# Products with V in two halves, and a re-ordered start and end of the attention loop

**Profiler page.** How to read it: one execution, slowest core, us unless ns; L and a number is a source line. 1 busy time by engine, 2 the same in 40 slices (tenths; PEclk the granted TensorE clock), 3 DMA queues, 4 the chain that set the end, 5 groups by cost and what they waited for, 6 DMA issues and landing times.

```text
span 732.4 us, 10328 instructions
## 1 busy us (share of the span) xinstructions
PE 668.0 (91%) x3580; PEld 391.9 (54%) x3580; DVE 588.4 (80%) x799; ACT 387.5 (53%) x736; POOL 183.4 (25%) x179
## 2 busy tenths in 40 slices
PE   2897999999999997999999999999999999899786
PEld 2785888778888883333333333333333333345565
DVE  6899777428767788779999999999999998763984
ACT  2341332102331243078878788888878888474242
POOL 2524232103221133012040130404022030130564
PEclk9999999999999996699999999999999999997969
DMA  8613443103000239801111101111110110000002
GB/s 312 148 31 84 130 116 108 63 1 115 29 1 1 70 83 166 95 22 35 31 47 27 43 9 43 33 31 47 27 43 11 45 31 10 16 17 1 0 30 86
DMA packets 23687, 41.01 MB, mean 56 GB/s; under 512 B 7488, under 2 KB 8832, under 8 KB 23128
## 3 DMA queue, kind: packets, MB, share of 16 engines
q1 hardware_dynamic: 23640, 40.40, 21.9%
HBM read 25.42 MB, written 2.22 MB: 38 GB/s over the span
## 4 chain that ended last, share of the span: by engine, by line
PE 54%; DVE 20%; ACT 10%; issue 9%; DMA 3%; POOL 3%; SPq 0%; POOLq 0%; DVEq 0%; ACTq 0%
PE PS L1568 15%; PE PS L1555 14%; ACT sb_PR L864 8%; PE PS L1404 5%; PE PS L1405 5%; PE PS L1406 5%; DVE sb_MX L1165 4%; PE PS L1512 3%; PE PS L1536 2%; DVE sb_XN L987 2%; DMA sb_QS<-sb_MT 2%; DVE sb_N L1032 1%; DVE sb_HF L1085 1%; DVE sb_UU L1079 1%; ACT sb_HH L736 1%
## 5 line engine op out<-in xcount | busy, mean ns | idle before, releaser
L1165 DVE TENSOR_REDUCE sb_MX<-PS 128x1 f32<-128x1024 f32 x256 | 300.6, 1217 | 36.3 <-PE PS L1536 35.7
L864 ACT ACTIVATE sb_PR<-PS 128x512 f32<-128x512 f32 x512 | 265.8, 605 | 61.5 <-PE PS L1555 60.7
L1536 PE MATMUL PS<-sb_KS,sb_QS 48*128 48x512 f32 x448 | 172.9, 463 | 0.6
L1555 PE MATMUL PS<-sb_QS,sb_KS 50*128 50x512 f32 x448 | 158.9, 444 | 16.0 <-ACT sb_PR L864 4.3
L1555 PEld LDWEIGHTS PS<-sb_QS,sb_KS 50*128 50x128 f32 x448 | 71.7, 184 | 135.9 <-ACT sb_PR L864 111.9
L1568 PE MATMUL PS<-sb_PR,sb_VS 128*32 128x512 f32 x1024 | 138.6, 614 | 1.7 <-ACT sb_OT L871 0.6
L1536 PEld LDWEIGHTS PS<-sb_KS,sb_QS 48*128 48x128 f32 x448 | 73.6, 184 | 7.5 <-DVE sb_MX L1165 2.9
L1404 PE MATMUL PS<-sb_XNH,sb_WH 128*128 128x512 f32 x176 | 69.7, 396 | 2.5 <-DVE sb_XNL L997 1.6
L1405 PE MATMUL PS<-sb_XNL,sb_WH 128*128 128x512 f32 x176 | 69.1, 393 | 0.0
L1406 PE MATMUL PS<-sb_XNH,sb_WL 128*128 128x512 f32 x176 | 69.0, 392 | 0.0
L489 POOL TENSOR_TENSOR sb_RSTD<-sb_MV,sb_NHALF 128x1 f32<-128x1 f32 (+2 forms) x26 | 15.3, 589 | 112.5 <-DVE sb_MV L1242 41.4
(11 more groups left out here) (195 smaller groups left out, 999.8 us busy)
## 6 DMA issues: line engine op xcount, KB each, us to landing
sb_QS<-sb_QP SPq DMA_DIRECT2D x96, 64.0 KB, 2.2
sb_P<-in_p SPq DMA_DIRECT2D x22, 256.0 KB, 2.8
sb_S<-in_s SPq DMA_DIRECT2D x22, 256.0 KB, 4.1
sb_KS<-sb_KP SPq DMA_DIRECT2D x6, 512.0 KB, 18.3
sb_S<-in_s SPq DMA_DIRECT2D x44, 64.0 KB, 2.2
sb_X<-in_x SPq DMA_DIRECT2D x4, 512.0 KB, 8.9
out<-sb_ZO SPq DMA_DIRECT2D x8, 256.0 KB, 2.0
sb_NUM<-sb_OT SPq DMA_DIRECT2D x60, 32.0 KB
```

The costliest lines, as they stand in the source:

```text
L864: act.activation(PR[:, s % 2, j], PS[:, key_bank(key_turn(U, s, j))], ACT.Exp, scale=float(HD) ** -0.5).then_inc(sem("exp_done"), 1)
L1165: dve.tensor_reduce(MX[:, par, i % LANES, i // LANES:i // LANES + 1], PS[:, b:b + 2], mybir.AxisListType.XY, ALU.max).then_inc(sem("max_do ...
L1536: ins = pe.matmul(PS[:, b + c], QS[at:at + SROWS, slot, j, P * qt:P * qt + P], keys(n // MAXT if isinstance(n, int) else None, g)[at:at + ...
L1555: pe.matmul(PS[:, key_bank(turn)], keys(U, U & (KVH - 1))[at:at + MROWS, P * s:P * s + P], QS[at:at + MROWS, U & (RING - 1), HEAD_AT[j] // ...
```

**Starting point.**

| what | value |
| --- | --- |
| median of 3 runs | 734.82 us (732.36 to 738.57) |
| the profiled execution: its time, its span | 734.32 us, 732.4 us |
| busy, TensorE / VectorE / ScalarE / GpSimd | 668.0 / 588.4 / 387.5 / 183.4 us |
| attention loop, first to last columns | about 311 to 660 us of the span |
| chain that ended last, products with V (L1568) | 15% of the span |
| chain that ended last, columns (L1555) | 14% |
| chain that ended last, exponentials (L864) | 8% |
| chain that ended last, maxima (L1165) | 4% |

**Computes.**

```python
q = bitnet_linear(hidden_states, q_weight, q_scale)   # sign weights, scaled, nan_to_num(+-1e6)
k = bitnet_linear(hidden_states, k_weight, k_scale)
v = bitnet_linear(hidden_states, v_weight, v_scale)
scores = jnp.einsum('bhqd,bhkd->bhqk', q, k) / np.sqrt(HEAD_DIM)
attn = jax.nn.softmax(scores, axis=-1)
out = jnp.einsum('bhqk,bhkd->bhqd', attn, v)
return bitnet_linear(out, o_weight, o_scale)           # needs mean(|o_weight|) per output
```

**Patch.**

1. Each product with V (but in unit 0) is made in two halves of 256 queries. The first half stands after the second columns of a step (after the third in step 0), the second half where the whole product stood. The output of a finished unit is copied after the last exponential of step 0 instead of the first of step 1.
2. Next queries: the test for finite values moves from VectorE to GpSimd, and the replacing copy of VectorE is made in two halves; ScalarE takes its part in step 1 of the next unit.
3. Start: the constant ones go to KF and KN ahead of the long loads of KS; ScalarE's own queue sends the first maxima; the row scores no longer wait for all projections to be copied; the sums of |o_weight| are one product with ones on the sum of four parts that GpSimd adds up, where there were four products.
4. End: the maxima of the last unit are turned one step sooner, and SyncE sends them before it publishes the inverses of the pair before.

```diff
-            for dst in (KF, KN): ...            # after load_ks()
-            sp.wait_ge(sem("mt_done"), 1)
-            load_maxima(0, 0)
...
+            load_ones(KF)
             load_qs(1, 1)
...
             load_group(KN, 1, "kn_loaded")
+            load_ones(KN)
             load_ks()
...
             collect(UNITS - 3, 1, PAIRS - 2, 1)
+            ahead(UNITS - 2, PAIRS - 1, (UNITS - 2) % RING, False)
             publish(PAIRS - 2, 1)
-            ahead(UNITS - 2, PAIRS - 1, (UNITS - 2) % RING, False)
...
             def next_q(i):
                 pool.tensor_copy(YC[:], YQ[:, i]).then_inc(sem("yc_done"), 1)
...
                 guard(YC[:])
+                pool.tensor_scalar(FIN[:], YC[:], 0.0, 0.0, ALU.mult, ALU.add).then_inc(sem("guard_step"), 1)
...
+            for n, (a, b) in enumerate(((0, 1), (2, 3), (0, 2))):
...
+                pool.tensor_tensor(RAWO[:, a], RAWO[:, a], RAWO[:, b], ALU.add).then_inc(sem("abso_done"), 1)
...
             maxima(0, 0)
+            act.wait_ge(sem("mt_done"), 1)
+            for a in range(LANES):
+                act.dma_start(f32(QS[LANE * a + SROWS:LANE * a + MROWS, 0]).rearrange("p h (q c) -> p (h q) c", c=P),
+                              MT[MAXT * a:MAXT * a + MAXT, 0]).then_inc(sem("m_loaded"), 16)
...
-                        if s == 1 and j == 0 and not first:
+                        if s == 0 and j == REP - 1 and not first:
...
-            def which_finite(q): ...            # VectorE tensor_scalar into FIN
-            def keep_finite(): ...              # VectorE copy_predicated of 512
+            def replace(half):
+                cs = slice(DIM // 2 * half, DIM // 2 * half + DIM // 2)
+                dve.copy_predicated(YC[:, cs], FIN[:, cs].bitcast(I32), YP[:, 0, cs]).then_inc(sem("finite_done"), 1)
...
+            def weigh(U, par, s, first, blocks, b):
+                if b == 0:
+                    pe.wait_ge(sem("exp_done"), U * (TT * REP) + REP * (s + 1))
+                    if s == 0:
+                        pe.wait_ge(sem("vs_done"), U + 1)
+                        if not first:
+                            pe.wait_ge(sem("ot_done"), U)
+                qs = slice(DIM // blocks * b, DIM // blocks * (b + 1))
                 for j in range(REP):
                     at = 32 * HEAD_AT[j]
-                    ins = pe.matmul(PS[at:at + 32, 6], VS[:, par, s], PR[:, s % 2, j], start=(s == 0),
-                                    stop=(s == TT - 1), tile_position=(0, at))
-                ins.then_inc(sem("pv_done"), 1)
+                    ins = pe.matmul(PS[at:at + 32, 6, qs], VS[:, par, s], PR[:, s % 2, j, qs],
+                                    start=(s == 0 and b == 0), stop=(s == TT - 1 and b == blocks - 1),
+                                    skip_group_check=blocks > 1, tile_position=(0, at))
+                if b == blocks - 1:
+                    ins.then_inc(sem("pv_done"), 1)
...
                 if (U, s) == (UNITS - 2, 4):
+                    maxima(U + 1, 1)
                     output_early(0)
...
-                    if s == CHAIN and left >= MAXT:
+                    if s == CHAIN and left == 2 * MAXT:
                         maxima(U + 1, 1 - par)
+                    blocks = 1 if first else 2
                     cols(0)
                     rows(0, 0)
                     rows(0, 1)
                     cols(1)
+                    if blocks == 2 and s > 0:
+                        weigh(U, par, s, first, blocks, 0)
                     cols(2)
                     rows(1, 0)
+                    if blocks == 2 and s == 0:
+                        weigh(U, par, s, first, blocks, 0)
                     cols(3)
                     rows(1, 1)
-                    weigh(U, par, s, first)
+                    weigh(U, par, s, first, blocks, blocks - 1)
...
-            pe.wait_ge(sem("ys_done"), len(PROJ))
             pe.wait_ge(sem("qs_loaded"), QS_SEM)
...
-                if n >= MAXT and n % 2 == 0: ...  # four products ONES x RAWO[:, k] into bank 6
                 if n == MAXT + 1:
+                    pe.wait_ge(sem("ys_done"), len(PROJ))
                     maxima(0, 0)
+                if n == MAXT + 4:
+                    pe.wait_ge(sem("abso_done"), 4)
+                    pe.matmul(PS[:, 6], ONES[:], RAWO[:, 0], start=True, stop=True).then_inc(sem("abso_sums"), 1)
```

More of the change, by code:

```diff
@@ L312, in _ @@
             sp.dma_start(X[:, 0:2], A["x"][:, 0:2]).then_inc(sem("x_loaded0"), 16)
-            sp.dma_start(BLK[:], A["blk"]).then_inc(sem("blk_loaded"), 16)
-            sp.dma_start(ID[:], A["ident"]).then_inc(sem("id_loaded"), 16)
+            sp.dma_start(BLK[:], A["blk"]).then_inc(sem("squares_loaded"), 16)
+            sp.dma_start(ID[:], A["ident"]).then_inc(sem("squares_loaded"), 16)
             sp.dma_start(W0[:], A["w0"]).then_inc(sem("w0_loaded"), 16)
@@ L437, in _, with load_ones @@
                 load_group(KF, 0, "kf_loaded", (part,))
+            def load_ones(dst):
+                for a in range(LANES):
+                    at = LANE * a + SROWS
+                    sp.dma_start(f32(dst[at:at + MROWS - SROWS]).rearrange("p (x c) -> p x c", c=P),
+                                 ONES[0:2 * TT]).then_inc(sem("ks_ones"), 16)
+            load_ones(KF)
             load_qs(1, 1)
@@ L524, in _, with rest @@
                 rstd(slice(t, t + 1), 3 + TT + t)
-            def rest(u, b, dst):
+            def rest(u, y, dst):
                 pool.wait_ge(sem("part_hi"), u + 1)
-                pool.tensor_tensor(dst[1], YP[:, b], f32(dst[0]), ALU.subtract).then_inc(sem("split_done"), 1)
+                pool.tensor_tensor(dst[1], y, f32(dst[0]), ALU.subtract).then_inc(sem("split_done"), 1)
             for u, (kind, c) in enumerate(EARLY):
@@ L537, in _ @@
                 else:
-                    rest(u, u % 2, [KP[:, e, c] if kind == "k" else QP[:, e] for e in range(2)])
+                    rest(u, YP[:, u % 2], [KP[:, e, c] if kind == "k" else QP[:, e] for e in range(2)])
                     pool.wait_ge(sem("split_done"), u + 1)
@@ L587, in next_q @@
                 pool.tensor_copy(YC[:], YQ[:, i]).then_inc(sem("yc_done"), 1)
-                pool.wait_ge(sem("yc_done"), i)
-                pool.sem_inc(sem("yc_ready"), 1)
+                pool.wait_ge(sem("yc_done"), i * 2 - 1)
+                pool.sem_inc(sem("yc_done"), 1)
                 guard(YC[:])
-                pool.wait_ge(sem("guard_step"), i * 2)
+                pool.tensor_scalar(FIN[:], YC[:], 0.0, 0.0, ALU.mult, ALU.add).then_inc(sem("guard_step"), 1)
+                pool.wait_ge(sem("guard_step"), i * 3)
                 pool.tensor_tensor(YP[:, 0], YP[:, 0], YN[:], ALU.add).then_inc(sem("guarded"), 1)
-                rest(i + (len(EARLY) - 1), 0, [QP[:, e] for e in range(2)])
+                rest(i + (len(EARLY) - 1), YC[:], [QP[:, e] for e in range(2)])
                 pool.wait_ge(sem("split_done"), i + len(EARLY))
@@ L601, in _ @@
             group_v(1, 1, 1, True)
+            pool.wait_ge(sem("abso_done"), 1)
+            for n, (a, b) in enumerate(((0, 1), (2, 3), (0, 2))):
+                if n == 2:
+                    pool.wait_ge(sem("abso_done"), 3)
+                pool.tensor_tensor(RAWO[:, a], RAWO[:, a], RAWO[:, b], ALU.add).then_inc(sem("abso_done"), 1)
             scaled_output()
@@ L769, in take, with high_part @@
                                    scale=SQK[:, col:col + 1]).then_inc(sem("ys_done"), 1)
-            def high_part(b, dst):
-                act.activation(dst, YP[:, b], ACT.Copy).then_inc(sem("part_hi"), 1)
+            def high_part(y, dst):
+                act.activation(dst, y, ACT.Copy).then_inc(sem("part_hi"), 1)
             for t in range(TT - 1):
@@ L789, in _ @@
                 else:
-                    high_part(u % 2, KP[:, 0, c] if kind == "k" else QP[:, 0])
+                    high_part(YP[:, u % 2], KP[:, 0, c] if kind == "k" else QP[:, 0])
             act.wait_ge(sem("wo_loaded"), 16)
@@ L805, in _ @@
             act.wait_ge(sem("qs_loaded"), 2 * QS_SEM)
-            act.wait_ge(sem("finite_done"), 1 + len(EARLY))
-            high_part(0, QP[:, 0])
+            act.wait_ge(sem("finite_done"), len(EARLY) + 2)
+            high_part(YC[:], QP[:, 0])
             maxima(0, 0)
+            act.wait_ge(sem("mt_done"), 1)
+            for a in range(LANES):
+                act.dma_start(f32(QS[LANE * a + SROWS:LANE * a + MROWS, 0]).rearrange("p h (q c) -> p (h q) c", c=P),
+                              MT[MAXT * a:MAXT * a + MAXT, 0]).then_inc(sem("m_loaded"), 16)
             act.wait_ge(sem("abso_sums"), 1)
@@ L889, in attend @@
                         route_high(1)
-                    if s == 6 and q is not None:
+                    if s == 1 and q is not None:
                         act.wait_ge(sem("qs_loaded"), q * (2 * QS_SEM))
-                        act.wait_ge(sem("finite_done"), q + len(EARLY))
-                        high_part(0, QP[:, 0])
```

(21 more changed lines are left out.)

**After the run.** Slower: a run takes 4.8% more time than it did.

The changed kernel took 794.79 us in the median of four runs (766.71, 772.86, 816.71 and 836.04), the kernel before 734.22 us (732.36 to 738.57, four runs). The mean granted clock of TensorE falls with them: 0.897, 0.891, 0.832 and 0.805 in that order. The ratio, 1.048 with a 95% interval of 1.037 to 1.058, goes by the two fastest runs, as the other two lie over 1.5% above the fastest; the profile is of the run of 766.71 us.

What follows compares the result with a forecast made beforehand. The prediction took a TensorE-ScalarE ring to set the loop's pace, with VectorE the bound after the change. Gains of 13 us in 13 units, 4 us at the start and 2 us near the end gave 734.8 - 19 = 716 us, range 702 to 731.

Steps and rivals of the forecast that it cites:

- The ring between TensorE and ScalarE: Attention loop: a chain of waits of 2.6 us a step sets the pace; the change cuts it to some 2.1 us.
- VectorE as the next bound: Attention loop: two maxima a step (2 x 1.216 us) cap the gain near 1.45 us a unit; 1.0 us taken, 13 units.
- The step that failed: Query work in the loop: moving the finite test to GpSimd lowers VectorE's bound a little; no separate size given.
- The prediction's rival for the slower side: Loop: a half product costs nearly 0.8 us instead of 0.5 us, starving VectorE; about 743 us, chance of slower 0.08.
- The start: Start: three of four sum products leave TensorE's way, first maxima no longer ride behind the long loads; 4 us gained.
- The end: Near the end: the last maxima's transfer, on the chain with 2.79 us, leaves SyncE sooner; 2 us gained.

**Why the prediction was wrong.**

The prediction was 716 us (702 to 731), faster; the kernel took 766.71 us in the profiled execution and 794.79 us in the median.

**The main cause.** The attention loop has 16 units of 8 steps. The change lets ScalarE split the next queries, made for every second unit, in step 1 of a unit where it was step 6 of the unit before:

```diff
-                    if s == 6 and q is not None:
+                    if s == 1 and q is not None:
...
-                attend(U, U % 2, False, False, U // 2 + 2 if U % 2 and U < UNITS - 3 else None)
+                attend(U, U % 2, False, False, U // 2 + 1 if U % 2 == 0 else None)
```

SyncE issues its transfers in program order and waited 64.6 us in the loop for those queries, where it had been 16.7 us. Behind them stood the denominators of the finished unit (the sums by which its softmax divides). VectorE, in order as well, waited for these six times, 10.7 us in all, and took no maxima; each time TensorE ran out of freed banks for about 1 us, and behind each of these gaps its granted clock fell from 1.00 to 0.50 (2.4 to 1.2 GHz), some 75 us in all between 325 and 690 us. With ScalarE's part of the split put back to its former step, VectorE's part moved up to go with it and everything else as changed (below: early queries), the kernel took 727.34 us against 736.15 us for the kernel before, with the clock at 1.00 from 325 to 620 us. With the split left late and only the denominators sent ahead of the queries it took 729.84 us against 734.17 us.

**The size of it.** At clock 0.50 VectorE, which then waits for rows, was busy for 12.06 of 20.4 us (59%), against 95% with early queries. The 75 us at the low clock so cost about 75 x (1 - 0.59 / 0.95) = 28 us, and the waits 10.7 us: 39 us, where the spans with late and early queries differ by 764.9 - 724.7 = 40.2 us. These two shares are worked out from rows, not measured by a run of their own. What was run is the stop alone: a pause of 1.74 us of VectorE at the same six places, with early queries, gave gaps of TensorE of 0.70 to 1.10 us and, behind three of the six, the half clock. It cost 18.3 us of the span, and 20.4 us between the first and the last copy of a unit's output in the loop. The pauses are 10.5 us of that, and three stretches of some 10 us at the low clock come by the same price to 11 us more.

**The ring between TensorE and ScalarE: right. VectorE as the next bound: right in size, not shown as the cause.** The prediction said that half a product leaves a ring of waits of 2.6 us a step, that the ring so falls to 2.1 us, that VectorE with two maxima (2.43 us) becomes the bound, and took 1.0 us a unit for it. At full clock the step is 2.46 us, and no exponential stands in the chain of waits any more. With early queries, 13 units took 266.1 us instead of 277.2 us, 0.85 us each. The halves alone, put into the kernel before, took 266.4 us for these units and 730.18 us against 736.15 us in all. But the chain of the kernel after runs along TensorE alone, and in unit 14, when no row scores are left and VectorE takes no maxima, a step still takes 2.46 us, with the clock at 1.00 (start us, duration us, engine, line; L1557 are columns, L1572 half products):

```profile
660.28 0.66 PE PS L1557 x2
660.94 0.57 PE PS L1572 x8
661.51 0.66 PE PS L1557 x2
662.17 0.57 PE PS L1572 x8
```

So TensorE's own columns and products take as long as two maxima; the 2.1 us were too low, and which of the two engines holds the step is open. That the gain came out as forecast is in part luck.

**The step that failed: the query work was taken as relief for VectorE only.** The prediction said that moving the finite test to GpSimd lowers VectorE's bound a little, and stopped there. It did not ask what the later split holds up. The trace of before had the answer, in two lines of SyncE's queue and one of VectorE; the fourth line is SyncE's of the kernel after:

```profile
352.80 3.76 SPq L387 DMA_DIRECT2D sb_QS<-sb_QP  x6
...
360.28 0.65 SPq L403 DMA_DIRECT2D sb_DC<-sb_OT  x1
...
367.67 0.35 DVE L1189 RECIPROCAL sb_RC<-sb_DC 128x32 f32<-128x32 f32 x1
```

```profile
364.08 3.76 SPq L387 DMA_DIRECT2D sb_QS<-sb_QP  x6
```

SyncE sent the six loads of queries at 352.8 us and the denominators at 360.3 us, and VectorE took their reciprocal at 367.7 us, so with some 1.8 us for the landing (taken from the kernel after) there were 5.6 us of slack before the use. In the kernel after the loads start at 364.1 us, 11.3 us later, or 8.1 us later counted from the copy of unit 0's output (335.9 and 339.1 us). That is more than the slack.

**The price of a stop was not in the forecast at all.** The prediction's rival for the slower side was a half product that costs 0.8 us instead of 0.5 us. It cost 0.57 us, so the two halves took 0.14 us more than the whole product with 1.00 us. The larger part of the loss, 28 of 39 us by the estimate above, came from the clock, of which the prediction does not speak; it stood at 1.00 in the loop before.

**The start: 4 us forecast, none gained.** With early queries the first copy of a unit's output came 1.0 us later than before. That difference alone tells little: with the halves alone and the start as before the change it came 1.2 us later too, as the clock there stayed at 0.50 to 317 us, where in the kernel before it had risen by 307 us. The chain shows why nothing was gained. The first maxima were to leave the queue behind the long loads of the keys. They left SyncE's queue but not those loads: from ScalarE's queue the transfer took 12.50 us where it had been 8.39 us, with the DMA engines fully busy in both (share 1.0 at 297 to 305 us). The long loads themselves were issued 3.1 us later (282.3 for 279.2 us), as the constant ones now stood ahead of them, and the first maxima landed 2 to 3 us after the DMA engines' share had fallen, at about 310 us instead of 307.5 us. The Trainium skill, on the page "DMA: Bandwidth & Descriptors" (section "Issuing engines are not separate DMA queues"), says that transfers of all issuing engines run on the same 16 DMA engines and interleave; this trace agrees. Meanwhile TensorE, with three of the four sum products gone, waited 4.8 us for the transfer, and its clock stayed at 0.50 from 297 to 321 us, where before it had risen to 0.99 at 309 to 313 us.

**The end: 2 us forecast.** The unit with the first output products became 2.0 us shorter, and the rest of the program behind it 1.9 us longer as changed (4.4 us with early queries). The wait for the last maxima left the chain, as forecast. What gave its gain back comes with the halves: with whole products and everything else as changed that rest was 86.9 us, 4.1 us shorter than before, and with the halves alone and the old end 94.8 us, 3.8 us longer. The clock differs there too: from 20 to 36 us behind the copy of unit 14's output it stood at 1.00 with whole products, at 0.69 before, at 0.79 as changed, at 0.61 with early queries and at 0.82 with the halves alone, which had spent some 10 us at half clock around that copy. Each of these is one profile, and why the clock fell there is not shown.

**What to carry to other kernels.**

When work is moved to a later place, follow every in-order queue that it feeds: the queue's next entries move too, and an engine that needs one of those may be the bound. A loop brought close to its bound has no slack left for a stop of a microsecond, and if TensorE's clock falls behind the stop, the price can be several times the stop itself (39 us for 10.7 us here, by the estimate above). So look at the granted clock by stretches before any other row when a kernel gets slower than its steps.

**What the runs showed of the hardware.**

A gap of about 1 us in TensorE's work (0.87 to 1.38 us) was followed by 3 to 20 us at 1.2 GHz at all six places of the changed kernel; the clock fell 1.7 to 2.0 us after the end of the gap. With the pause of VectorE it fell behind three of six gaps: of five gaps of 1.10 us three were followed by the half clock and two were not. With whole products it fell behind gaps of 0.51, 0.53 and 1.08 us and stayed at 1.00 behind gaps of 0.54 and 1.02 us. And at one and the same place, the wait for the last maxima, TensorE stood idle for 3.02 us in the kernel before and kept its 1.00, while with the halves alone it stood idle for 1.69 us and the clock fell for some 10 us. The line of the kernel before:

```profile
638.43 0.73 PE L1555 MATMUL PS<-sb_QS,sb_KS 50*128 50x512 f32 x4 [3.02 <-DMA sb_QS<-sb_MT]
```

So the length of the gap does not settle it, and what does is open. The Trainium skill, on the page "TensorE: Matmul & The Clock Gate" (section "HAM oscillation — how this bites in real kernels"), describes waits between bursts of matmuls that throw the clock back, so that each burst begins at half rate. The changed kernel shows such a fall, but there the work behind the gap began at full rate and fell to half rate only then; behind the 3.02 us in the kernel before it did not fall.

The time of the changed kernel spread over 9% (766.71 to 836.04 us), and with it the mean clock (0.897 to 0.805), while the kernels whose clock stayed up from 325 to 620 us spread over 0.8 to 2.3%. Only one of its runs was profiled, so where the slower ones lost their clock is not shown.
